# Rope sides in tiles of 128 partitions, interleaved row transfers and new orders in an attention layer

## The chip, the core and the metric

The kernel runs on one core of a Trainium2 chip. The metric is device microseconds of one execution, as the median of several runs. Beside it stands one execution that the hardware profiler recorded. The engines are PE (matmul; PEld is its weight load), DVE (vector), ACT (scalar), POOL and SP, which here only issues DMAs.

## The reference

One transformer layer on x of 8 x 256 x 256 in float32, with 16 heads of 16 channels:

```python
qkv = layernorm(x) @ w_qkv + b_qkv               # per head: q, k, v
q = q * cos + rotate_half(q) * sin               # the names are swapped: cos holds sines
k = k * cos + rotate_half(k) * sin
logits = where(causal, q @ k.T / sqrt(16), -9e15)
x = x + softmax(logits) @ v @ w_o + b_o
scale = mean(abs(weight)); w_t = clip(round(weight / scale), -1, 1) * scale
x = x + layernorm(x) @ w_t.T + bias
```

`rotate_half` puts the negated second half of a head's 16 channels (side 1) in front of its first half (side 0).

## The kernel before

**Stages of a batch.** Each of the 8 batches goes through the same steps. `first_statistics` (DVE), `deviation` (POOL) and `first_normalise` (ACT) make the normalised x. PE transposes it into `a0_ps`; ACT and DVE split it into a rounded part `xn_h` and a rest `xn_l`. `qk_project(z, s)` multiplies it with the columns of q and k, as three products of such parts, into two PSUM banks. `rope_products` (DVE, lines 804 to 818) multiplies that with the two tables into `rope_c` and `rope_s`, `rope_sum` (POOL, line 255) adds them into `roped`, `high_parts` (ACT, line 550) rounds the sum into `parts`, and `low_parts` (DVE, line 261) puts the rest beside it. SP then moves `parts` into `qk_rows` (line 279), where the channels of a head stand on partitions, as the operands of the scores.

**Layout of q and k.** A heads' parity r has its own half of the 128 partitions of `qk_rows`. `qk_columns` sorts the columns by r, then q or k, then side, channel and pair of heads, so a product's 128 partitions are both sides of one parity. `rotate_half` swaps the sides, and therefore each `rope_s` is made by two instructions of 64 partitions, one for each side, that read one half and write the other. A half of `qk_rows` has 48 rows of products (16 channels times three: high by high, high by low, low by high), three constant rows of a strip mask and two rows for the maxima: 51 rows go into `scores`, 53 into `scores_t`. The transfer of one part writes 16 rows of one half, three partitions apart.

**Scores.** `scores(a, m)` (PE) fills two banks, `maxima` (DVE) reduces them, and the next group waits for both maxima. The maxima of a batch are split, transposed and moved into the last rows of `qk_rows`. `scores_t` then makes transposed scores with the maxima taken off, `exps` (ACT) and `causal` (POOL) make the probabilities and `values` (PE) the outputs. Transposes, the projection, a second normalisation and the ternary linear layer follow.

**Order.** Nothing schedules at run time: each engine runs a list of calls written out by hand, in order, and semaphores make it wait. A wait holds up all that stands behind it on its engine. `qk_rows` has three buffers (SLOTS). `parts` has one: `high_parts(z, r)` waits until all six transfers of batch z - 1 have landed. The constant rows of the three buffers are moved first, by six transfers of `spare_r` (line 270).

## Time and profile before

| what | before |
|---|---|
| median of 3 runs (lowest, highest) | 259.22 us (259.1, 260.18) |
| the profiled execution | 257.38 us |
| its span, from first to last instruction | 255.3 us |
| PE, PEld busy | 197.3, 151.6 us |
| DVE, ACT, POOL busy | 173.6, 108.6, 111.9 us |
| mean granted TensorE clock | 0.872 |
| DMA of `parts` into `qk_rows` | 48 of 256 KB, median 6.7 us from issue to landing |

Busy time is the union of an engine's instructions. A matmul's end is modelled, so PE is not at its peak where it is busy. The granted clock is a share of full speed.

### The profile page before, as it was taken

How to read it: one execution, taken by the hardware profiler on the slowest of the kernel's cores; microseconds unless marked ns; L12 is line 12 of the kernel's file. 1: busy time of each engine (PE TensorE's matmuls, PEld its weight loads, DVE VectorE, ACT ScalarE, POOL GpSimd, SP SyncE). 2: the span in 40 equal slices, each digit the busy share in tenths (PEclk: the TensorE clock that was granted, in tenths of full speed). 3: DMA queues.
4: the chain of work that ended last, by engine and by line, in shares of the span. 5: the costliest groups of instructions: out<-in, count | busy, mean ns of one | idle time of the engine just before them, and what ended most of it. 6: DMA issues, size and time to landing. Idle time of an engine off the chain costs nothing.

```text
span 255.3 us, 4850 instructions
## 1 busy us (share of the span) xinstructions
PE 197.3 (77%) x1850; PEld 151.6 (59%) x1850; DVE 173.6 (68%) x381; ACT 108.6 (43%) x204; POOL 111.9 (44%) x203
## 2 busy tenths in 40 slices
PE   5093836865988849999895989639889999996964
PEld 1062734744855538768664887429667786773732
DVE  0669648799798996999996469925987676130321
ACT  3233104025164253687147414623457475855110
POOL 1464042222654054569436107721567574938040
PEclk9779785597795985999999689956999999998899
DMA  6952968904917800493176011950198101010001
GB/s 242 310 152 63 133 73 124 123 2 103 131 24 143 108 4 1 87 130 39 46 158 91 3 41 47 141 69 0 43 153 103 47 3 47 2 44 0 12 29 41
DMA packets 15638, 19.88 MB, mean 78 GB/s; under 512 B 1512, under 2 KB 10856, under 8 KB 15616
## 3 DMA queue, kind: packets, MB, share of 16 engines
q1 hardware_dynamic: 15328, 18.80, 42.0%
q10 hardware_dynamic: 288, 0.79, 0.8%
q8 instruction: 14, 0.23, 0.4%
q14 instruction: 8, 0.07, 0.1%
HBM read 4.15 MB, written 2.10 MB: 24 GB/s over the span
## 4 chain that ended last, share of the span: by engine, by line
PE 32%; DVE 29%; DMA 17%; issue 8%; POOL 5%; ACT 4%; SPq 3%; POOLq 0%; DVEq 0%; ACTq 0%
DMA qk_rows<-parts 14%; DVE rope_s L817 9%; DVE neg_max L836 9%; PE a_ps L1105 6%; PE c_ps L1211 5%; DVE rope_c L814 4%; DVE parts L261 4%; PE score_ps L1143 4%; PE pv_ps L1192 4%; PE scoret_ps L1168 3%; PE score_ps L1137 3%; SPq L279 2%; ACT probs L558 2%; DMA v_bias<-in_b_v 2%; POOL probs L395 2%
## 5 line engine op out<-in xcount | busy, mean ns | idle before, releaser
L836 DVE TENSOR_REDUCE neg_max<-score_ps 128x2 f32<-128x512 f32 (+1 forms) x96 | 61.6, 683 | 21.5 <-PE score_ps L1143 20.9
L558 ACT ACTIVATE probs<-scoret_ps 128x512 f32<-128x512 f32 x96 | 52.2, 598 | 32.9 <-PE scoret_ps L1168 32.8
L395 POOL TENSOR_SCALAR_AFFINE_SELECT probs<-probs 128x256 f32<-128x256 f32 (+1 forms) x96 | 45.8, 499 | 39.6 <-ACT probs L558 38.4
L255 POOL TENSOR_TENSOR roped<-rope_c,rope_s 128x512 f32<-128x512 f32 x16 | 20.6, 1288 | 42.0 <-DVE rope_s L817 42.0
L1137 PE MATMUL score_ps<-tri_bf,ident_bf 64*128 64x128 bf16 (+1 forms) x96 | 17.7, 268 | 23.7 <-DVE neg_max L836 12.5
L817 DVE SCALAR_TENSOR_TENSOR rope_s<-a_ps,qk_bias,const 64x256 f32<-64x256 f32 x64 | 31.0, 484 | 0.9
L1143 PE MATMUL score_ps<-qk_rows 51*128 51x128 f32 (+1 forms) x256 | 30.3, 343 | 0.0
L1168 PE MATMUL scoret_ps<-qk_rows 53*128 53x256 f32 (+1 forms) x256 | 27.3, 313 | 3.9 <-ACT probs L558 2.6
L1192 PE MATMUL pv_ps<-probs,v 128*32 128x128 f32 (+1 forms) x512 | 26.6, 348 | 2.7 <-POOL probs L395 2.7
L550 ACT CAST parts<-roped 128x512 fp32r<-128x512 f32 x16 | 9.9, 619 | 43.1 <-POOL roped L255 31.4
L1168 PEld LDWEIGHTS scoret_ps<-qk_rows 53*128 53x128 f32 x256 | 19.0, 196 | 11.7 <-ACT probs L558 5.2
L1137 PEld LDWEIGHTS score_ps<-tri_bf,ident_bf 64*128 64x128 bf16 x96 | 5.8, 99 | 32.3 <-DVE neg_max L836 15.4
L1105 PE MATMUL a_ps<-xn_h,wqk_h 128*128 128x256 f32 x64 | 22.8, 357 | 2.0 <-DVE xn_l L865 2.0
L1143 PEld LDWEIGHTS score_ps<-qk_rows 51*128 51x128 f32 x256 | 22.5, 231 | 0.5
L1192 PEld LDWEIGHTS pv_ps<-probs,v 128*32 128x32 f32 x512 | 14.7, 113 | 11.7 <-POOL probs L395 3.5
L1105 PE MATMUL a_ps<-xn_h,wqk_l 128*128 128x256 f32 x64 | 20.9, 327 | 0.0
L1105 PE MATMUL a_ps<-xn_l,wqk_h 128*128 128x256 f32 x64 | 20.8, 325 | 0.0
L814 DVE SCALAR_TENSOR_TENSOR rope_c<-a_ps,qk_bias,const 128x256 f32<-128x256 f32 x32 | 15.4, 483 | 7.6 <-PE a_ps L1105 7.1
L412 POOL TENSOR_TENSOR x_bias<-x,linear_bias 128x512 f32<-128x512 f32 x8 | 10.2, 1280 | 21.6 <-DVE x L874 21.6
L261 DVE TENSOR_TENSOR parts<-roped,parts 128x256 fp32r<-128x256 f32 x32 | 15.9, 544 | 3.5 <-ACT parts L550 3.4
L1105 PEld LDWEIGHTS a_ps<-xn_h,wqk_h 128*128 128x128 f32 x64 | 15.3, 239 | 4.4 <-issue 3.9
L1211 PE MATMUL c_ps<-wf_t,xn_t 128*128 128x256 f32 x64 | 17.5, 420 | 0.2 <-ACT xn_t L592 0.2
(89 smaller groups left out, 355.6 us busy)
## 6 DMA issues: line engine op xcount, KB each, us to landing
qk_rows<-parts SPq DMA_DIRECT2D x48, 256.0 KB, 6.7
xs<-in_x SPq DMA_DIRECT2D x8, 256.0 KB, 5.8
out_y<-xs SPq DMA_DIRECT2D x8, 256.0 KB, 2.2
wqkv<-in_w_qkv ACTq DMA_DIRECT2D x2, 384.0 KB, 3.9
qk_rows<-spare_r SPq DMA_DIRECT2D x6, 80.0 KB
const<-in_consts SPq DMA_DIRECT2D x1, 256.0 KB, 4.5
wo<-in_w_o SPq DMA_DIRECT2D x1, 256.0 KB, 4.9
wf<-in_w_f SPq DMA_DIRECT2D x1, 256.0 KB, 5.2
```

Source lines behind the costliest of these rows:

```text
L261: last = eng.tensor_tensor(parts[:, r, slot, :], roped[:, r, w], parts[:, r, 3 * w, :].bitcast(F32), ALU.subtract)
L395: nc.gpsimd.affine_select(out=blk, in_=blk, compare_op=ALU.is_ge, fill=0.0, base=0, pattern=[[0, blk.shape[1]], [1, P]], channel_multiplie ...
L558: nc.scalar.activation(probs[n // 6][:, n % 6, :], scoret_ps[n % 2][:], ACT.Exp, scale=HD ** -0.5).then_inc(exp_done, 1)
L814: nc.vector.scalar_tensor_tensor(rope_c[:, r, w], src, bias, cos, ALU.add, ALU.mult)
L817: last = nc.vector.scalar_tensor_tensor(rope_s[to, r, w], src[of], bias[of], sin[of], ALU.add, ALU.mult)
L836: nc.vector.tensor_reduce(neg_max[a % 2][:, t, r, pairs.start:pairs.stop], score_ps[r][:].rearrange("p (h k) -> p h k", k=keys), AX.X, ALU ...
L1105: last = mm(dst, wpart[:, c, cols], xpart[:, c, :], start=c == 0 and xpart is xn_h and wpart is wqk_h, stop=c == C - 1 and xpart is xn_l)
L1137: mm(diagonal, (ident_bf if i == r else swap_bf)[rows, :], tri_bf[rows, 0:len(pairs), :], start=i == 0, stop=False, skip_group_check=True)
L1143: last = mm(dst[:, i * keys:(i + 1) * keys], rows[:, 0, t * P:(t + 1) * P], rows[:, 1, 0:keys], start=False, stop=u == pairs[-1], skip_gro ...
L1168: last = mm(dst[:, i * width:(i + 1) * width], rows[:, 1, t * P:(t + 1) * P], rows[:, 0, t * P:S], start=True, stop=True)
L1192: last = mm(pv_ps[VW * i:VW * (i + 1), base + t * P:base + S], v[c % SLOTS][:, t, 4 * g + i, :], src, start=t == 0, stop=t == 1)
L1211: last = mm(c_ps[:, cols], src_t[:, c, t * P:(t + 1) * P], w[:, c, :], start=c == 0, stop=c == C - 1)
```

## The change

The columns of q and k are sorted by side first. A product's 128 partitions are then one side of both parities, `rope_products(z, s)` makes `rope_c` of side s and `rope_s` of the other side with one instruction each, and the sign of `rotate_half` goes from the table into `rope_sum` (a subtraction for side 0). A sum of either side needs the products of both. `low_parts` becomes one instruction for q and k together; for side 0 it moves to POOL from batch 1 on, and the sum of side 1 of batch 0 moves to DVE. A row transfer carries one side: 16 rows, 8 in each half, eight partitions apart. The rows 6 and 7 of every eight stay for constants, so the constant source grows from 40 partitions of 512 values to 128 of 1024, a constant transfer from 80 to 256 KB, and `scores` reads 62 rows, `scores_t` 64. The low transfers read two parts that don't lie side by side. The constant source is copied by ACT instead of POOL. All engines get a new order.

```diff
-BELOW = PROD
-MAXROW = PROD + S // STRIP - 1
-ROWS_IN = MAXROW + 2
+APART = 8
+SPARE = 6
+MAXROW = ROWS - 2
...
-        MOVED = (HIGH, slice(0, 2), slice(2, 4))
+        HIGH, LOW = slice(0, 4, 3), slice(1, 3)
+        MOVED = (HIGH, slice(0, 3, 2), slice(1, 4, 2))
+        FIRST_ROW = ((0, 4, 1), (5, 2, 3))
...
-            wait(eng, rope_mul, 2 * z + r + 1)
-            wait(eng, low_made[r], z)
-            eng.tensor_tensor(roped[:, r], rope_c[:, r], rope_s[:, r], ALU.add).then_inc(rope_made[r], 1)
+            wait(eng, rope_mul, 2 * z + 2)
+            wait(eng, low_made[s], z)
+            eng.tensor_tensor(roped[:, s], rope_c[:, s], rope_s[:, s], ALU.add if s else ALU.subtract).then_inc(rope_made[s], 1)
...
-            for w, slot in ((1, LOW_K), (0, LOW_Q)):
-                last = eng.tensor_tensor(parts[:, r, slot, :], roped[:, r, w], parts[:, r, 3 * w, :].bitcast(F32), ALU.subtract)
-            last.then_inc(low_made[r], 1)
+            eng.tensor_tensor(parts[:, s, LOW, :], roped[:, s], parts[:, s, HIGH, :].bitcast(F32),
+                              ALU.subtract).then_inc(low_made[s], 1)
...
-                for r in range(2):
-                    sp.dma_start(qk_rows[i][ROWS * r + BELOW:ROWS * r + ROWS_IN].bitcast(F32),
-                                 spare_r[:].bitcast(F32)).then_inc(const_rows_in[i], 16)
+                for j in range(APART - SPARE):
+                    sp.dma_start(qk_rows[i][SPARE + j::APART].bitcast(F32),
+                                 spare_r[:, j].bitcast(F32)).then_inc(const_rows_in[i], 16)
...
-                sp.dma_start(qk_rows[z % SLOTS][ROWS * r + part:ROWS * r + PROD:GROUPS].bitcast(F32),
-                             parts[:, r, MOVED[part], :].bitcast(F32)).then_inc(rows_in[z % SLOTS], 16)
+                sp.dma_start(qk_rows[z % SLOTS][FIRST_ROW[s][part]::APART].bitcast(F32),
+                             parts[:, s, MOVED[part], :].bitcast(F32)).then_inc(rows_in[z % SLOTS], 16)
...
-                    for side in range(2):
-                        of, to = (slice(ROWS * i, ROWS * (i + 1)) for i in (side, 1 - side))
-                        last = nc.vector.scalar_tensor_tensor(rope_s[to, r, w], src[of], bias[of], sin[of], ALU.add, ALU.mult)
+                    last = nc.vector.scalar_tensor_tensor(rope_s[:, 1 - s, w], src, bias, sin, ALU.add, ALU.mult)
...
-            scores(0, 0)
-            xn_transpose(2, rope_mul, 4)
...
+            qk_project(2, 0, v_made, 2)
+            qk_project(2, 1, xnl_made, 3)
             scores(0, 0)
...
-    r, w, side, i, u = np.meshgrid(range(2), range(2), range(2), range(HALF), range(PAIRS), indexing="ij")
+    side, w, r, i, u = np.meshgrid(range(2), range(2), range(2), range(HALF), range(PAIRS), indexing="ij")
```

What the orders come to is shown at three places. The first is the start of DVE's list, before: `v_bias_cols` is the copy of the value bias, `stats` and `mean_var` the statistics of x, `wqk_l` the low part of the weights, and the casts make masks.

```order
L824 COPY v_bias_cols<-v_bias 128x256
L743 BN_STATS stats<-xs 128x6 x2
L746 BN_AGGR mean_var<-stats 128x2 x2
L754 TENSOR_TENSOR wqk_l<-wqkv,wqk_h 128x512 x2
L765 CAST ident_bf<-const 128x128
L766 CAST ident_r<-const 128x128
```

The same place in the change, down to the copy:

```order
L750 BN_STATS stats<-xs 128x6 x2
L753 BN_AGGR mean_var<-stats 128x2 x2
L761 TENSOR_TENSOR wqk_l<-wqkv,wqk_h 128x512
L772 CAST ident_bf<-const 128x128
L773 CAST ident_r<-const 128x128
L776 CAST swap_bf<-const 128x64
L777 CAST tri_bf<-const 64x256
L776 CAST swap_bf<-const 128x64
L777 CAST tri_bf<-const 64x256
L766 TENSOR_TENSOR wv_l<-wqkv,wv_h 128x512
L761 TENSOR_TENSOR wqk_l<-wqkv,wqk_h 128x512
L750 BN_STATS stats<-xs 128x6 x2
```

The copy of the value bias, which waits for a load, moved from the front to behind the second batch's statistics (two rows below the last one shown).

The second place is DVE's list around the products of batch 6, before, from the maxima between its two parities; `x` is a residual sum and `neg_max` a maximum.

```order
L836 TENSOR_REDUCE neg_max<-score_ps 128x2 x2
L814 SCALAR_TENSOR_TENSOR rope_c<-a_ps,qk_bias,const 128x256
L817 SCALAR_TENSOR_TENSOR rope_s<-a_ps,qk_bias,const 64x256 x2
L814 SCALAR_TENSOR_TENSOR rope_c<-a_ps,qk_bias,const 128x256
L817 SCALAR_TENSOR_TENSOR rope_s<-a_ps,qk_bias,const 64x256 x2
L874 TENSOR_TENSOR x<-c_ps,x_bias 128x512
L261 TENSOR_TENSOR parts<-roped,parts 128x256 x2
L836 TENSOR_REDUCE neg_max<-score_ps 128x2 x2
L261 TENSOR_TENSOR parts<-roped,parts 128x256 x2
```

In the change, from the last products of batch 6 on; `xs` is the layer's output.

```order
L823 SCALAR_TENSOR_TENSOR rope_c<-a_ps,qk_bias,const 128x256
L824 SCALAR_TENSOR_TENSOR rope_s<-a_ps,qk_bias,const 128x256
L843 TENSOR_REDUCE neg_max<-score_ps 128x4 x2
L893 TENSOR_TENSOR xs<-c_ps,x_bias 128x512
L843 TENSOR_REDUCE neg_max<-score_ps 128x4 x2
L843 TENSOR_REDUCE neg_max<-score_ps 128x2 x2
L261 TENSOR_TENSOR parts<-roped,parts 128x512
```

The eight products of a batch now stand in one row, and one low part of 512 is left of four of 256, behind three pairs of maxima.

The third place is ACT's list around the first `exps`, before: `max_t` is the copy of the transposed maxima, `parts` a high part (of batch 2 above the `exps`, of batch 3 below), `xn` a normalised x.

```order
L544 COPY max_t<-a_ps 32x256
L564 CAST xn_h<-a_ps 128x512
L550 CAST parts<-roped 128x2x256
L568 ACTIVATE xn<-xs,shift,rstd 128x256 x2
L558 ACTIVATE probs<-scoret_ps 128x512 x8
L550 CAST parts<-roped 128x2x256
```

In the change, where both rows of `parts` are those of batch 3:

```order
L574 ACTIVATE xn<-xs,shift,rstd 128x256 x2
L550 COPY max_t<-a_ps 32x256
L556 CAST parts<-roped 128x2x256
L564 ACTIVATE probs<-scoret_ps 128x512 x2
L556 CAST parts<-roped 128x2x256
L564 ACTIVATE probs<-scoret_ps 128x512 x2
```

The high parts of batch 3 moved from behind eight `exps` to in front of them and between them.

## Rows read from the trace of the kernel before

**Rows 1.** Windows: stretch, length, busy of PE, PEld, DVE, ACT, POOL; PEclk, DMA, GB/s.

```profile
0.00:37.80 37.80, 18.78 (x96) 13.70 (x96) 21.25 (x52) 9.12 (x16) 13.17 (x27) 0.84 0.69 165
37.80:141.00 103.20, 82.78 (x834) 65.49 (x834) 90.03 (x195) 46.63 (x88) 45.73 (x83) 0.84 0.54 81
102.00:128.00 26.00, 23.84 (x266) 19.07 (x264) 25.11 (x55) 15.66 (x30) 16.50 (x30) 1.00 0.52 74
141.00:199.00 58.00, 48.55 (x471) 38.54 (x467) 41.18 (x84) 27.08 (x52) 26.27 (x44) 0.85 0.42 66
199.00:255.30 56.30, 47.22 (x456) 33.91 (x454) 21.13 (x50) 25.76 (x49) 26.67 (x50) 0.96 0.07 25
```

**Rows 2.** Chain of waits, 141 to 172 us: start, length, what.

```profile
149.80 0.48 DVE rope_c L814
...
162.52 0.55 SPq L279
...
163.12 7.93 DMA qk_rows<-parts
...
171.10 0.61 PE score_ps L1137 x4
```

**Rows 3.** Chain of waits, first 40 us.

```profile
3.64 4.51 DMA v_bias<-in_b_v
...
27.92 9.79 DMA qk_rows<-parts
...
37.84 0.61 PE score_ps L1137 x4
```

**Rows 4.** Windows of line 817 alone (64-partition products): stretch, length, DVE busy.

```profile
37.80:141.00 103.20, 15.48 (x32) 0.84 0.54 81
141.00:199.00 58.00, 7.74 (x16) 0.85 0.42 66
```

**Rows 5.** Windows of line 261 alone (low parts): stretch, length, DVE busy.

```profile
37.80:141.00 103.20, 7.66 (x20) 0.84 0.54 81
141.00:199.00 58.00, 5.69 (x8) 0.85 0.42 66
```

**Rows 6.** Timeline of DVE, 23 to 27 us: start, busy, line, operation.

```profile
23.45 1.83 DVE L261 TENSOR_TENSOR parts<-roped,parts 128x256 fp32r<-128x256 f32 x2
25.31 0.69 DVE L865 TENSOR_TENSOR xn_l<-a_ps,xn_h 128x512 fp32r<-128x512 f32 x1
25.92 0.75 DVE L261 TENSOR_TENSOR parts<-roped,parts 128x256 fp32r<-128x256 f32 x2
```

**Rows 7.** The page's groups: the sums; count, busy us, mean ns, idle before.

```profile
L255 POOL TENSOR_TENSOR roped<-rope_c,rope_s 128x512 f32<-128x512 f32 x16 | 20.6, 1288 | 42.0 <-DVE rope_s L817 42.0
```

**Rows 8.** Windows as in rows 1: loads, constant rows, one transfer, queued transfers.

```profile
0.00:13.00 13.00, 3.59 (x8) 1.04 (x8) 4.28 (x17) 4.12 (x6) 3.48 (x11) 0.84 0.86 278
16.20:20.20 4.00, 2.64 (x23) 2.43 (x21) 3.50 (x10) 0.00 (x0) 1.51 (x5) 1.00 0.31 66
23.75:25.15 1.40, 0.45 (x4) 0.21 (x2) 1.40 (x2) 0.70 (x2) 1.25 (x1) 1.00 0.76 187
31.50:35.50 4.00, 1.77 (x13) 1.48 (x12) 3.45 (x8) 0.00 (x0) 1.64 (x2) 1.00 1.07 125
```

**Rows 9.** Line 305 in the first microsecond: the load of batch 0's x.

```profile
L305 SPq DMA_DIRECT2D xs<-in_x x1: 448/448/448, 0.8 to 0.8; - x1
...
DMA to landing us min/median/max: 3.7/3.7/3.7
```

**Rows 10.** The page's DMA part.

```profile
HBM read 4.15 MB, written 2.10 MB: 24 GB/s over the span
```

**Rows 11.** Line 279 from 22 to 23 us: the first high move, alone in its queue.

```profile
L279 SPq DMA_DIRECT2D qk_rows<-parts x1: 662/662/662, 22.5 to 22.5; - x1
...
DMA to landing us min/median/max: 3.9/3.9/3.9
```

**Rows 12.** Chain of waits, 45 to 56 us: twelve matmuls of `qk_project` of batch 2.

```profile
46.55 2.86 PE a_ps L1105 x12
```

More of the change, by code:

```diff
@@ L644, in _ @@
             o_copy(1, 0)
+            exps(2, 0)
+            second_normalise(0)
+            o_copy(1, 1)
             xn_high(5)
-            high_parts(4, 1)
-            exps(2, 0)
-            first_normalise(6)
+            xn2_t_copy(0)
+            v_copy(4)
             exps(2, 1)
-            o_copy(1, 1)
             exps(2, 2)
-            second_normalise(0)
+            attn_t_copy(1)
             exps(2, 3)
-            v_copy(4)
-            xn2_t_copy(0)
+            o_copy(2, 0)
@@ L669, in _ @@
             exps(3, 2)
-            xn2_t_copy(1)
+            exps(3, 3)
+            max_t_copy(4)
             attn_t_copy(2)
-            exps(3, 3)
-            v_copy(5)
             exps(3, 4)
             high_parts(6, 0)
-            max_t_copy(4)
+            o_copy(3, 0)
+            high_parts(6, 1)
             exps(3, 5)
-            high_parts(6, 1)
+            o_copy(3, 1)
+            second_normalise(2)
             xn_high(7)
-            o_copy(3, 0)
             exps(4, 0)
-            o_copy(3, 1)
+            xn2_t_copy(2)
@@ L1259, in _ @@
             scores(1, 2)
-            qk_project(3, 0, maxt_made, 1)
+            scores_t(0, 1)
             scores(1, 3)
-            scores_t(0, 1)
-            qk_project(3, 1, xnl_made, 4)
             scores_t(0, 2)
@@ L1313, in _ @@
[L1313 to L1328 removed]
+            qk_project(5, 0, v_made, 5)
@@ L1329, in _ @@
+            scores(3, 5)
+            scores_t(2, 2)
+            qk_project(5, 1, attn_made, 3)
+            attn_transpose(1)
+            scores_t(2, 3)
+            scores(4, 0)
             values(2, 0)
             values(2, 1)
-            scores(4, 4)
+            scores_t(2, 4)
+            scores(4, 1)
+            maxima_transpose(3, rope_mul, 11)
+            xn_transpose(6, rope_mul, 12)
+            scores_t(2, 5)
+            scores(4, 2)
+            ternary_linear(0)
+            scores(4, 3)
@@ L1332, in _ @@
             scores_t(3, 0)
+            attn_project(1)
             values(2, 2)
             values(2, 3)
+            v_project(5, maxt_made, 4)
+            scores(4, 4)
             scores_t(3, 1)
+            o_transpose(2, xnl_made, 7)
+            xn2_transpose(1)
+            scores_t(3, 2)
             scores(4, 5)
-            o_transpose(2, xnl_made, 7)
-            scores_t(3, 2)
-            scores(5, 0)
-            xn2_transpose(1)
-            attn_transpose(2)
-            scores_t(3, 3)
@@ L1355, in _ @@
+            ternary_linear(1)
+            scores(5, 1)
+            scores_t(3, 4)
             values(3, 0)
             values(3, 1)
-            scores_t(4, 0)
-            scores(5, 4)
+            scores(5, 2)
+            scores_t(3, 5)
+            attn_project(2)
+            scores(5, 3)
             values(3, 2)
             values(3, 3)
+            xn_transpose(7, rope_mul, 14)
+            v_project(6, maxt_made, 5)
+            scores(5, 4)
+            scores_t(4, 0)
+            xn2_transpose(2)
@@ L1361, in _ @@
+            scores(5, 5)
             scores_t(4, 1)
-            scores(5, 5)
             o_transpose(3, xnl_made, 8)
+            qk_project(7, 0, v_made, 7)
             scores_t(4, 2)
+            qk_project(7, 1, attn_made, 7)
             scores(6, 0)
+            scores_t(4, 3)
+            maxima_transpose(5, rope_mul, 15)
             attn_transpose(3)
-            scores_t(4, 3)
-            qk_project(7, 0, v_made, 7)
-            xn2_transpose(2)
-            qk_project(7, 1, attn_made, 7)
@@ L1371, in _ @@
             ternary_linear(2)
-            maxima_transpose(5, rope_mul, 15)
             scores(6, 1)
             scores_t(4, 4)
+            attn_project(3)
+            scores(6, 2)
+            scores_t(4, 5)
             values(4, 0)
             values(4, 1)
-            scores_t(4, 5)
-            scores(6, 2)
-            attn_project(3)
             scores(6, 3)
```

435 lines of the change are left out of this document (208 added, 227 removed).

## The prediction

> **What bounds the kernel now.** I first cut the span into four stages at three starts of `scores` and read the busy time of each engine in each [rows 1]: 37.8 us until the first score, 103.2 us in which batches 0 to 4 get their scores, 58.0 us for batches 5 and 6, and 56.3 us for batch 7 and the end. In the second stage DVE works 90.0 of 103.2 us (87%) and PE 82.8 (80%): DVE leads, PE is close behind. In the third DVE falls to 41.2 of 58.0 while PE keeps 48.6: something else is waited for. The chain of waits of that stage names it [rows 2]: the rope products of batch 6 start at 149.80, the last low rows are issued at 162.52, land 7.93 us after that wait, and the scores of batch 6 start at 171.10, that is 21.3 us from the first product to the first score. In the first stage the chain begins with a load of 1 KB that holds up DVE until 8.15 us and ends with rows of batch 0 that land at 37.71 [rows 3]. In the fourth stage the products and low parts of all batches are done: the counts of stages two and three, 32 + 16 products and 20 + 8 low parts [rows 4, 5], with the first stage's 16 and 4, are all there are, so the change has little to take there.
>
> **Rope products and low parts on DVE.** A product of 64 partitions costs 0.484 us (15.48 us for 32) [rows 4]. The change makes one of 128 partitions out of two of 64; products of 128 partitions stand in the same chain at 0.48 [rows 2], so I take the same time. That is 4 instructions less of 12 per batch, 1.94 us: 7.7 us in stage two, 3.9 in stage three. Two low parts of 256 become one of 512, and one of each two goes to POOL from batch 1 on. The nearest row for 512 elements is `xn_l` with 0.69 us [rows 6]. Stage two has 20 low parts, 7.66 us [rows 5]; five of 0.69 take their place: 4.2 us less. Stage three: 5.69 less 2 x 0.69, 4.3 us less. The price: POOL gets seven operations of some 1.29 us [rows 7], about 9 us, and a DVE operation with two SBUF inputs beside one of POOL takes longer: a pair of low parts took 1.83 us while POOL summed, and 0.75 without [rows 6]. The same pairing returns in the new order, with one operation on each side; 0.5 to 1 us per batch, which lies beside the DMA of the high rows. The Trainium skill says so too (SBUF — State Buffer, "Who interferes with whom": a VectorE instruction with two SBUF inputs contends with a GpSimd one that reads SBUF); by it the two low parts of a batch run one behind the other, which is what these rows show, and the sum stays as it is.
>
> **The sums wait for both sides.** Now the sum of r needs six products, 3.0 us; afterwards either sum needs all eight of the batch, 3.9 us. This lies on the path of the rows, and is in the walk below.
>
> **The row transfers.** All six of a batch move 256 KB, before and after. A transfer alone took 1.40 us (187 GB/s); with others queued behind and before it 125 GB/s, 2.1 us each; the constant rows, five neighbouring partitions of one half, 66 GB/s [rows 8]. So rows that stand closer run slower. The new ones stand eight apart in both halves, further apart than any in these rows; but the low moves become pieces of 1 KB where they had 2 KB. No row shows this pattern. From below I have the lone transfer's 1.40, from above 2.1, and beyond it the 4.0 us at 66 GB/s; I take 1.4, because its pieces are 1 KB too. The Trainium skill (SBUF — State Buffer, "Door 1: The DMA port swizzle") counts ports: both patterns reach 8 of 16, the old one with up to three of its sixteen rows on one port, the new one with two on each. At its 27.2 GB/s for a port that gives, as an estimate, 1.8 us before and 1.2 after; the queued 2.1 us fits that, the lone 1.40 us does not.
>
> **Stage one.** x of batch 0 lands at 0.8 + 3.7 = 4.5 us [rows 9], but DVE stands in front of its statistics until 8.15 us for `v_bias` [rows 3]. The new order takes statistics first: 3.6 us earlier. Products take 3.9 instead of 5.8. Against this the constant rows grow from 0.48 to 1.57 MB (six of 80 KB, then six of 256) in the same queue ahead of the rows of batch 0, and their source from 80 to 512 KB. The loads read 4.15 MB [rows 10] and ran at 278 GB/s [rows 8]; they end at about 15 us, and 432 KB more takes them to 16.6. Then 6 constant transfers and 6 of batch 0, 12 x 1.4 = 16.8, and 1.2 us from the last packet to the landing (22.5 + 3.9 less 25.15) [rows 8, 11]: 34.6 us. The new order also puts `qk_project` of batch 2 and the ternary weights in front of the first score; PE and DVE come out at about the same time by that. First score at 35 instead of 37.8: 2.8 us gained. With 1.2 us per transfer it is up to 5 us, with 2.1 it is 43.0, 5.2 us lost.
>
> **Stage two.** Moved to stage one: two `qk_project` at 2.86 us [rows 12], 5.7 us of PE; on DVE seven operations of 512 elements (five of the ternary weights, their sum, one `xn_l`), 4.8 us at 0.69. DVE: 90.0 - 7.7 - 4.2 - 4.8 = 73.3; at its present share of 0.87 that needs 84 us. PE: 82.8 - 5.7 = 77.1; at its present 0.80 it needs 96 us, at the best share of a stretch, 23.84 of 26.00 [rows 1], 84 us. So PE is next late. I take 88: 15 us gained, bounds 7 and 19. ACT takes a new order here: the first `exps` now stand behind `high_parts(3, 0)`, which wait for the rows of batch 2. With 1.4 us per transfer a batch of rows takes 11.6 us from landing to landing (2.0 for two high parts and issues, 8.4, 1.2), so these land at about 34.6 + 23.2 = 58 us. `scores_t` of batch 0, which the `exps` read, start only after all scores and maxima of that batch; I count no loss, and a longer wait there belongs to rival 2.
>
> **Stage three.** The walk from first product to first score: products 3.9, sum 1.3, high part 0.6, issue to packet 1.3 (22.5 to 23.75), transfers 8.4, landing 1.2: 16.7; with one pair of maxima between, 17.5 to 18, against 21.3. Two of these walks lie in the stage, 3.7 us each, 7.4. What is late next is PE: 48.6 us at 0.92 need 53. I take 52: 6 us gained, bounds 0 and 10.
>
> **Sum.** 2.8 + 15 + 6 = 23.8 us off a span of 255.3: 231.5. The profiled execution took 257.38, 2.1 us more than its span: 233.6. The median of the runs stands 0.7% above the profiled one (259.22 to 257.38): 235.
>
> **Rivals.**
> 1. *The row transfers are no faster* (2.1 us), so that the change doesn't do there what its new rows are made for. For it: six still queue one behind the other, and the low moves are cut into 1 KB pieces. Against it: the lone transfer, which has the same pieces. The first score comes 5.2 us later, stage three gains 2, stage two its 15, since 15.8 us from landing to landing stays below the 17.6 us between batches (88 / 5): 255.3 - 11.8 = 243.5, run time 247. The number of ports alone, 8 of 16 before and after (the Trainium skill, SBUF — State Buffer, "Door 1: The DMA port swizzle"), would give this one.
> 2. *PE or the in-order queues take over at today's shares.* For it: PE is at 0.80 and 0.84 in stages two and three already, with a clock of 0.84 and 0.85; less DVE time only makes DVE wait. Against it: in 102 to 128 us PE reaches 0.92 beside a DVE at 0.97 [rows 1]. Stage one 0, two 7, three 0: 248.3, run time 252.
> 3. *Slower than before: the new row pattern is slow*, as the constant rows are. With t us per transfer the first score is at 17.8 + 12t, each batch follows after 3.2 + 6t, and the end is 56 us behind the eighth [rows 1]: 96 + 54t. It exceeds 255.3 from t = 2.95; at 4.0 it is 312, run time 316. For it: 66 GB/s has been seen in this very tile. Against it: those were five rows side by side on one half.
> 4. *All bounds at their good ends*: 5 + 19 + 10: 221, run time 225 or a little less.
>
> **How the numbers follow.** Forecast 0.57; rows no faster 0.18; shares of today 0.14; slow rows 0.06; all good 0.05. With stage two at one of its bounds the forecast is 231 to 243; rivals 1 and 2 reach to 252, rival 4 to 224. A range of 222 to 251 leaves out most of rival 3, half of rival 2 and the edges: under 2 in 10. Faster by over 0.5% (which is about what a measurement of this kernel can tell from no change) are all but rival 3 and some worse mix of 1 and 2: 0.90; within 0.5%: 0.03; slower: 0.07.
>
> **What would show it.** Products: 64 of 128 partitions at 0.48 us, DVE busy for some 22 us less in all. Rows: the landing times of a burst 1.4 us apart, not 2.1; the median to landing under 6 us. Stage one: statistics at about 4.6 us, the first score at 33 to 37. Stages two and three: PE over 0.88 busy, DVE under it, and few waits of `scores` for rows. Wrong it is if the first score comes after 40 us, if `scores` still wait for rows in the last three batches, or if PE stays at 0.80 with DVE idle: then the orders of the queues, which I cannot price from these rows, decide.

## The result and the profile after

The change takes the kernel from 259.16 us (median of four runs, 256.62 to 260.18) to 221.21 us (220.12 to 224.49): a ratio of 0.853, 95% interval 0.845 to 0.862. The ratio leaves out the run of 224.49 us, which is a slow one, 2.0% above the fastest. The profiled execution took 221.26 us with a span of 219.2. The sign was right, the forecast of 235 was 13.8 us too high, and 221.2 lies just under the range's lower end of 222.

The stages after, cut at the same three starts of `scores` as before (those of batches 0, 5 and 7), with the columns of [rows 1]:

```profile
0.00:33.00 33.00, 21.30 (x126) 16.33 (x127) 22.62 (x58) 11.07 (x19) 15.26 (x30) 1.00 0.93 235
33.00:121.90 88.90, 77.06 (x822) 62.21 (x824) 73.51 (x155) 45.91 (x88) 49.74 (x83) 0.88 0.46 94
121.90:160.40 38.50, 37.33 (x433) 29.60 (x434) 30.75 (x65) 23.25 (x46) 27.17 (x42) 1.00 0.48 99
160.40:219.20 58.80, 49.81 (x475) 35.95 (x474) 21.23 (x50) 28.23 (x54) 28.05 (x53) 0.93 0.07 24
```

And the kernel before, cut at exactly these starts (the cuts of [rows 1] lie up to 0.7 us later):

```profile
0.00:37.80 37.80, 18.78 (x96) 13.70 (x96) 21.25 (x52) 9.12 (x16) 13.17 (x27) 0.84 0.69 165
37.80:140.30 102.50, 82.12 (x822) 64.85 (x822) 90.03 (x195) 46.63 (x88) 45.73 (x83) 0.84 0.55 82
140.30:198.30 58.00, 48.50 (x468) 38.56 (x470) 41.18 (x84) 26.61 (x52) 25.62 (x42) 0.85 0.42 66
198.30:255.30 57.00, 47.92 (x466) 34.52 (x466) 21.13 (x50) 26.23 (x50) 27.33 (x51) 0.96 0.07 25
```

| stage | before | after | gained | forecast |
|---|---|---|---|---|
| to the first score | 37.8 | 33.0 | 4.8 | 2.8 |
| scores of batches 0 to 4 | 102.5 | 88.9 | 13.6 | 15 |
| scores of batches 5 and 6 | 58.0 | 38.5 | **19.5** | **6** |
| batch 7 and the end | 57.0 | 58.8 | -1.8 | 0 |
| span | 255.3 | 219.2 | 36.1 | 23.8 |

The span missed by 12.3 us, and stage three alone by 13.5. PE now works 37.33 of its 38.50 us (97%) at full granted clock. The page's busy lines and the shares of the chain show the bound passing to PE; on the page before, the chain was 32% PE, 29% DVE and 17% DMA:

```profile
PE 185.5 (85%) x1850; PEld 144.1 (66%) x1850; DVE 148.1 (68%) x327; ACT 108.5 (49%) x205; POOL 120.2 (55%) x208
...
PE 54%; DVE 13%; POOL 12%; DMA 7%; issue 7%; ACT 5%; SPq 2%; POOLq 0%; ACTq 0%
```

The chain of the first 40 us (start, length, what) is to be set beside [rows 3, 9]: it begins with x instead of `v_bias`, and rows are still its last link.

```profile
0.79 3.81 DMA xs<-in_x
4.62 0.75 DVE stats L750 x2
...
23.53 9.34 DMA qk_rows<-parts
32.88 0.14 issue
33.01 0.40 PE score_ps L1138 x4
```

Three windows of DMA, in the row transfers of batch 1, in the constant rows, and in the rows of batch 2, are to be set beside [rows 8]; the last two columns are the DMA share and GB/s:

```profile
36.00:42.00 6.00, 4.71 (x30) 3.93 (x28) 5.08 (x12) 1.03 (x2) 1.88 (x2) 0.62 1.14 210
18.00:24.00 6.00, 4.14 (x33) 3.72 (x32) 5.15 (x11) 3.21 (x6) 1.55 (x1) 1.00 1.08 207
47.00:52.00 5.00, 5.00 (x38) 4.40 (x36) 3.94 (x11) 0.00 (x0) 0.00 (x0) 0.62 1.10 200
```

256 KB (262,144 bytes) at 200 to 210 GB/s are 1.25 to 1.31 us for a transfer in a queue, where before it was 125 GB/s and 2.1 us. The constant rows, now eight apart too, run at 207 instead of 66 GB/s. The new rows are further apart and in both halves at once; no run changes one of these without the other, so which of them makes the rows faster stays open.

The products (line 824) and low parts (line 261), with durations in ns as minimum/median/maximum, are to be set beside [rows 4 to 6]:

```profile
L824 DVE SCALAR_TENSOR_TENSOR rope_s<-a_ps,qk_bias,const x32: 471/474/476, 14.9 to 143.5; 128x256 f32<-128x256 f32 x32
```

```profile
L261 DVE TENSOR_TENSOR parts<-roped,parts x9: 677/685/1069, 20.2 to 147.6; 128x512 fp32r<-128x512 f32 x9
L261 POOL TENSOR_TENSOR parts<-roped,parts x7: 1270/1271/1279, 33.7 to 146.5; 128x512 fp32r<-128x512 f32 x7
```

### The profile page after: what moved, and what is told of

Same layout as the page of the kernel before. It is cut to its first block, busy times and chain, and to the rows that moved or that the text cites. A ratio compares the mean times of both kernels' runs of the same rounds, so it can differ in the third digit from the quotient of the medians.

```text
span 219.2 us, 4794 instructions
## 1 busy us (share of the span) xinstructions
PE 185.5 (85%) x1850; PEld 144.1 (66%) x1850; DVE 148.1 (68%) x327; ACT 108.5 (49%) x205; POOL 120.2 (55%) x208
## 4 chain that ended last, share of the span: by engine, by line
PE 54%; DVE 13%; POOL 12%; DMA 7%; issue 7%; ACT 5%; SPq 2%; POOLq 0%; ACTq 0%
PE c_ps L1212 11%; PE a_ps L1106 7%; PE pv_ps L1193 7%; PE scoret_ps L1169 6%; PE score_ps L1144 5%; DVE neg_max L843 5%; DMA qk_rows<-parts 4%; PE a_ps L1118 4%; PE score_ps L1138 4%; POOL probs L393 4%; PE c_ps L1052 2%; PE a_ps L1203 2%; POOL roped L256 2%; ACT probs L564 2%; DVE rope_s L824 2%
## 5 line engine op out<-in xcount | busy, mean ns | idle before, releaser
L843 DVE TENSOR_REDUCE neg_max<-score_ps 128x2 f32<-128x512 f32 (+1 forms) x96 | 61.5, 682 | 16.0 <-PE score_ps L1144 15.3
L393 POOL TENSOR_SCALAR_AFFINE_SELECT probs<-probs 128x256 f32<-128x256 f32 (+1 forms) x96 | 46.4, 502 | 32.8 <-ACT probs L564 31.4
L1169 PE MATMUL scoret_ps<-qk_rows 64*128 64x256 f32 (+1 forms) x256 | 26.0, 304 | 2.6 <-ACT probs L564 1.8
L1193 PE MATMUL pv_ps<-probs,v 128*32 128x128 f32 (+1 forms) x512 | 25.5, 336 | 2.9 <-POOL probs L393 2.7
L1144 PE MATMUL score_ps<-qk_rows 62*128 62x128 f32 (+1 forms) x256 | 27.7, 317 | 0.0
L1169 PEld LDWEIGHTS scoret_ps<-qk_rows 64*128 64x128 f32 x256 | 18.9, 194 | 7.9 <-ACT probs L564 3.9
L1106 PE MATMUL a_ps<-xn_h,wqk_h 128*128 128x256 f32 x64 | 20.3, 317 | 2.8 <-DVE xn_l L872 2.8
L1144 PEld LDWEIGHTS score_ps<-qk_rows 62*128 62x128 f32 x256 | 20.0, 205 | 0.2
L1106 PE MATMUL a_ps<-xn_l,wqk_h 128*128 128x256 f32 x64 | 19.0, 297 | 0.0
L410 POOL TENSOR_TENSOR x_bias<-x,linear_bias 128x512 f32<-128x512 f32 x8 | 10.2, 1277 | 13.8 <-DVE x L881 13.8
L823 DVE SCALAR_TENSOR_TENSOR rope_c<-a_ps,qk_bias,const 128x256 f32<-128x256 f32 x32 | 15.3, 477 | 3.6 <-PE a_ps L1106 3.6
L1212 PE MATMUL c_ps<-wo,attn_t 128*128 128x256 f32 x64 | 15.9, 391 | 0.7 <-ACT attn_t L594 0.5
L1106 PEld LDWEIGHTS a_ps<-xn_h,wqk_h 128*128 128x128 f32 x64 | 13.2, 207 | 4.7 <-issue 3.5
L1138 PE MATMUL score_ps<-tri_bf,swap_bf 64*128 64x128 bf16 (+1 forms) x96 | 16.0, 252 | 0.0
L603 ACT COPY o_t<-pv_ps 128x512 f32<-128x512 f32 x16 | 9.3, 584 | 13.1 <-PE pv_ps L1193 13.1
```

The costliest lines, as they stand in the source:

```text
L393: nc.gpsimd.affine_select(out=blk, in_=blk, compare_op=ALU.is_ge, fill=0.0, base=0, pattern=[[0, blk.shape[1]], [1, P]], channel_multiplie ...
L410: nc.gpsimd.tensor_tensor(x2_bias[:], x2[:], spread(linear_bias[:, 1], 1, T), ALU.add).then_inc(x2_bias_made, 1)
L823: nc.vector.scalar_tensor_tensor(rope_c[:, s, w], src, bias, cos, ALU.add, ALU.mult)
L843: nc.vector.tensor_reduce(neg_max[a % 2][:, t, r, pairs.start:pairs.stop], score_ps[r][:].rearrange("p (h k) -> p h k", k=keys), AX.X, ALU ...
L1106: last = mm(dst, wpart[:, c, cols], xpart[:, c, :], start=c == 0 and xpart is xn_h and wpart is wqk_h, stop=c == C - 1 and xpart is xn_l)
L1138: mm(diagonal, (ident_bf if i == r else swap_bf)[rows, :], tri_bf[rows, 0:len(pairs), :], start=i == 0, stop=False, skip_group_check=True)
```

## The experiments

In each, the kernel before ran on the same chip; ratios are to it.

**Layout and orders apart.** Theory: the layout (fewer DVE instructions, faster rows) gives the gain. Rivals: the orders give it; or they need each other. The first kernel has the new orders of all engines and the old layout:

```diff
-        FIRST_ROW = ((0, 4, 1), (5, 2, 3))
...
+        MOVED = (HIGH, slice(0, 2), slice(2, 4))
...
-                    last = nc.vector.scalar_tensor_tensor(rope_s[:, 1 - s, w], src, bias, sin, ALU.add, ALU.mult)
+                    for side in range(2):
+                        of, to = (slice(ROWS * i, ROWS * (i + 1)) for i in (side, 1 - side))
+                        last = nc.vector.scalar_tensor_tensor(rope_s[to, r, w], src[of], bias[of], sin[of], ALU.add, ALU.mult)
```

> The new orders of all engines with the layout of before: products in halves, row transfers three rows apart in one half, two low parts of 256 for each parity, 80 KB constants. Theory A (the gain needs the cheaper products and the faster rows, since the new orders put ACT's and POOL's work behind them): 245 to 262 us, first score after 40 us, DVE busy about 170 us. Theory B (the orders alone carry the gain; products and rows were off the path): 222 to 235 us.

Measured: 257.87 us, ratio 0.9925 (0.9885 to 0.9965). The profiled one of its ten executions took 890.3 us and shows nothing of the others, so the rows come from one more run.

> The new orders with the old layout once more, for its profile: 258 us. By the theory that both layout and orders are needed, with the old layout the new orders lose in stage two what they gain at the start: the first score at 35 to 37 us, DVE over 0.85 busy in the stage of batches 0 to 4, which takes 100 us or more, and a granted clock under 0.9 in it. By the rival that the new orders are bad at one place only, one wait of over 5 us on rows or on exponentials stands out.

Measured: 261.2 us in one run, 3.3 us over the median above; its first score comes at 38.0 us, later than expected. Stages two and three (columns of [rows 1]):

```profile
38.00:148.40 110.40, 89.27 (x823) 70.56 (x822) 84.25 (x175) 44.66 (x86) 50.18 (x88) 0.77 0.52 76
148.40:198.00 49.60, 40.85 (x433) 31.51 (x434) 37.56 (x76) 24.45 (x48) 27.64 (x46) 0.92 0.53 83
```

Stage three is 8.4 us shorter than before, stage two 7.9 us longer. DVE is busy 76% there, less than expected, while the clock is 0.77: the loss is not DVE's load alone. No wait of PE for rows is longer than 3.9 us, so no single place stands out as the rival has it.

The second kernel has the new layout and the lists of before; only the sum, high and low part of side 0 of batch 4 stand beside those of side 1, since either sum now needs both (the sum in POOL's list, against the kernel before):

```diff
-            rope_sum(4, pool, 0)
             causal(1, 2)
...
+            rope_sum(4, pool, 0)
             rope_sum(4, pool, 1)
```

> The new layout (products of 128 partitions, rows eight apart, one low part of 512) with the orders of before; only the sum, the high and the low part of side 0 of batch 4 are put beside those of side 1, since a sum now needs both products. Theory A (DVE time and rows were what batches waited for): 232 to 243 us, DVE busy about 152 us, landings in a burst 1.3 us apart. Theory B (without new orders the time freed on DVE turns into waiting): 248 to 257 us.

Measured: 239.56 us, ratio 0.9225 (0.9162 to 0.9287). Stage three:

```profile
129.70:181.00 51.30, 46.38 (x468) 37.34 (x470) 36.44 (x76) 26.91 (x53) 26.64 (x45) 0.90 0.34 75
```

So the orders alone bring about 2 us, the layout alone 20, both 38: neither explains the result by itself. The layout alone gains 6.7 us in stage three, about what the prediction gave the whole change there (6).

**What DVE time and row time are worth in the new order.** The products of `rope_s` are cut into halves of 64 partitions again; nothing else changes:

```diff
-                    last = nc.vector.scalar_tensor_tensor(rope_s[:, 1 - s, w], src, bias, sin, ALU.add, ALU.mult)
+                    for half in range(2):
+                        of = slice(ROWS * half, ROWS * (half + 1))
+                        last = nc.vector.scalar_tensor_tensor(rope_s[of, 1 - s, w], src[of], bias[of], sin[of], ALU.add, ALU.mult)
```

> The changed kernel with each rope_s product made by two instructions of 64 partitions again: 32 DVE instructions and 15 us of DVE time more, nothing else. If DVE still bounds stage two, about 10 us more (231 us); if PE has become the bound, as 77.1 of 88.9 us in stage two and 37.3 of 38.5 us in stage three say, 2 to 5 us more (223 to 226 us).

Measured: 243.63 us, ratio 0.9376 (0.9313 to 0.9440): 22.4 us over the changed kernel for 18.2 us of DVE (166.3 for 148.1 busy), more than either theory expected. From the first scores of batch 0 to those of batch 3, the changed kernel first, then this one:

```profile
33.00:83.70 50.70, 41.41 (x400) 33.01 (x401) 41.48 (x91) 23.05 (x44) 25.61 (x43) 0.80 0.48 96
```

```profile
35.00:98.70 63.70, 46.86 (x401) 37.13 (x400) 50.77 (x105) 22.23 (x42) 28.62 (x46) 0.71 0.36 75
```

13.0 us more for 9.3 us of DVE; the same 400 matmuls take PE 5.5 us longer at a lower clock. That the lower clock is what makes the loss larger than the DVE time isn't shown by this run.

The next kernel adds three transfers of 256 KB per batch into an unused buffer, one behind the second high transfer and one in front of each pair of low ones:

```diff
+            def extra(z, i):
+                wait(sp, scratch_in, 48 * (z - 1))
+                sp.dma_start(scratch[3 * (z % 2) + i::APART].bitcast(F32),
+                             spare_r[:, 0].bitcast(F32)).then_inc(scratch_in, 16)
```

> The changed kernel with three more transfers of 256 KB a batch into a scratch tile, between those of the rows, so that a batch's rows take about 11.7 us in the queue, as six at 2.0 us did before, and not 7.8. If the rows are hidden after the first score, only that comes later by 3.9 us: 225 us. If the gain of stage three came from faster rows, its waits come back: 230 us or more.

Measured: 237.21 us, ratio 0.9149 (0.9083 to 0.9214), 16.0 us more. PE's waits (us in all, times, longest) show where. First the changed kernel, whose only wait of `scores` for rows is that of the first score (its wait for the maxima's rows was one of 0.8 us), then this one:

```profile
PE score_ps L1138 <- DMA qk_rows<-parts: 2.6, 1, 2.6
```

```profile
PE score_ps L1149 <- DMA qk_rows<-parts: 10.3, 4, 5.8
PE scoret_ps L1180 <- DMA qk_rows<-max_t: 5.0, 1, 5.0
```

The rows are hidden only because they are short: with 3.9 us more of them per batch, `scores` wait for rows three more times (4.5 us in all, beside the 5.8 of the first score), and `scores_t` wait for the maxima's rows for 4.2 us more once. The first score is 3.9 us later, stage two 6.9 us longer, and stage three only 3.4:

```profile
132.70:174.60 41.90, 37.45 (x432) 29.58 (x434) 30.08 (x63) 24.34 (x48) 28.03 (x44) 1.00 0.63 135
```

So under the new orders slow rows alone don't bring the 58.0 us of stage three back, and the expectation was right in its time but not in its reason. Products in halves don't either: 42.6 us in the kernel above.

The low parts of side 0 of batches 1 to 7 go back from POOL to DVE:

```diff
-            low_parts(1, pool, 0)
...
+            low_parts(1, dve, 0)
```

> The changed kernel with the low parts of side 0 of batches 1 to 7 on DVE again instead of POOL: seven instructions of 0.69 us more on DVE (4.8 us), seven of 1.27 us less on POOL (8.9 us). Theory A (DVE's time in the stage of batches 0 to 4 counts more than one for one in this order, as with the products in halves, where 18 us of DVE time cost 22 us): 225 to 229. Rival 1 (one for one, in the second stage only): five instructions, 3.4 us, 224 to 225. Rival 2 (POOL and DVE reading SBUF side by side cost as much as the move gave): 219 to 222.

Measured: 221.21 us, ratio 0.8541 (0.8491 to 0.8590). That is the time of rival 2: seven low parts of 0.69 us added 2.9 us to DVE, not 4.8 (151.0 for 148.1 busy), and these cost nothing that can be measured. Part of the difference is one operation on `max_parts`, 343 ns in the mean here and 513 in the changed kernel. DVE time is not worth the same everywhere. A likely reason, not tested, is that the products stand ahead of all six transfers, the low parts behind the high ones.

**The start.** First, the copy of `v_bias` in front of the statistics again:

```diff
+            value_bias()
             first_statistics(0)
```

> The changed kernel with one edit: the copy of the value bias, which waits for a load, stands first on DVE again, in front of the first statistics, as it did before the change. Theory A (the start is held up by the DMA of weights, constant rows and rows of batch 0, which lie beside this wait): statistics of batch 0 start about 4 us later, at 8 to 9 us, and the first score less than 1.5 us later: 221 to 223. Rival (the prediction's own account, in which the statistics are the head of the chain of the start): all of the 3.6 us come back, 225 or more.

Measured: 223.50 us, ratio 0.8641 (0.8598 to 0.8683), between the two. The statistics start 4.1 us later (8.7), the first score 1.7 later (34.7), the scores of batch 3 3.9 later (87.6). Of the 3.6 us that the prediction counted, about half shows at the first score; the rest lies beside other work there. Second, the constant rows of two buffers behind the rows of batch 0:

```diff
-            load_rows(2)
             load_rows(0)
-            load_rows(1)
             move_high(0, 0)
...
             move_low(0, 1)
+            load_rows(1)
+            load_rows(2)
```

> The changed kernel (221.2 us) with the constant rows of two of the three buffers moved behind the row transfers of batch 0: SP issues the two constant transfers of buffer 0, the six transfers of batch 0, and then the four other constant transfers. Theory A (the start is held up by DMA: the last rows of batch 0 land at 32.9 us and the first score follows at 33.0): four transfers of 1.25 us leave the queue ahead of batch 0, so the first score comes up to 5 us earlier, until PE or DVE are late themselves; some 2 to 4 us in the end, 217 to 219. Rival (PE and DVE are as late as the rows at that point, or the time is given back where batch 1 waits for its constant rows): 220 to 223.

Measured: 220.15 us, ratio 0.8497 (0.8445 to 0.8549): the first score at 31.4 instead of 33.0, and a time that can't be told from the changed kernel's. That is what the rival expected, but not for its first reason: rows are still the last link in front of the first score (7.50 us of DMA, landed at 31.29). The constant rows held 1.6 us of the start; behind them the transfers of batch 0 themselves decide, which can't begin before their parts are made.

**The numbers of the rows.** Six other first rows, all eight apart:

```diff
-        FIRST_ROW = ((0, 4, 1), (5, 2, 3))
+        FIRST_ROW = ((0, 1, 2), (3, 4, 5))
```

> The changed kernel with another numbering of the rows: the six transfers of a batch start at rows 0, 1, 2 (side 0) and 3, 4, 5 (side 1) of every eight, where the changed kernel has 0, 4, 1 and 5, 2, 3. All else is the same. Theory A (what makes a transfer fast is that its 16 rows stand eight apart in both halves; which of the six comes when doesn't matter): landings of a queued burst 1.2 to 1.4 us apart as before, 220 to 223. Rival (a transfer runs beside its neighbour in the queue, and the two must lie on rows of different parity or different fours to do so): landings 1.6 to 2.1 us apart, first score 2 to 5 us later, 226 to 236.

Measured: 223.81 us, ratio 0.8618 (0.8548 to 0.8687), which overlaps the changed kernel's. From issue to landing:

```profile
DMA to landing us min/median/max: 3.3/5.0/10.5
```

The changed kernel has 3.2/5.1/9.3, and the run with 31 extra matmuls below, with the old numbers, has a longest of 10.5 too. Queued transfers are no slower by the median, so which of the six comes when doesn't matter to them; whether the 2.6 us are more than chance stays open.

**Whether PE's work in stage three was a floor.** The prediction took it as one. In the kernel before, PE waits for rows in front of the first scores of batch 5 and of batch 6 (start, length, what; in brackets the wait), and then the clock is at half:

```profile
140.34 0.28 PE L1137 MATMUL score_ps<-tri_bf,ident_bf 64*128 64x256 bf16 x1 [2.58 <-DMA qk_rows<-parts]
...
171.10 0.39 PE L1137 MATMUL score_ps<-tri_bf,ident_bf 64*128 64x256 bf16 x1 [3.90 <-DMA qk_rows<-parts]
```

```profile
144.00:146.00 2.00, 2.00 (x7) 1.62 (x6) 1.29 (x2) 0.54 (x2) 0.46 (x2) 0.50 0.04 8
...
172.00:174.00 2.00, 2.00 (x14) 1.48 (x12) 1.48 (x4) 0.47 (x1) 0.00 (x0) 0.50 0.00 0
```

With the edit below it gets 32 extra matmuls of zeros into a bank that is free at that time, in front of the first scores of batch 5 (10), its last (6) and the first of batch 6 (16), where PE waits:

```diff
+            warm(10, x2_made, 2)
             scores(5, 0)
...
+            warm(6, x2_made, 3)
             scores(5, 5)
...
+            warm(16, x2_made, 3)
             scores(6, 0)
```

> The kernel before with 32 extra matmuls of zeros at three places of stage three: 10 in front of the first scores of batch 5, 6 in front of its last and 16 in front of the first of batch 6, where PE stood 2.6, 1.5 and 3.9 us. This asks whether the 48.5 us that PE was busy there was a floor, as the prediction had it. Theory A (it was not: after the waits the granted clock was 0.50 from 142.5 to 149.5 and from 166 to 176, and the same matmuls took up to twice as long: eight of the projection 3.71 us where they take 1.92 elsewhere): the granted clock of that stage rises from 0.85 to 0.93 or more, PE's busy time without the extra ones falls to 42 to 45 us, and the projection of batch 6 comes earlier; 254 to 257 us. Rival (PE's time there is what it is; rows and DVE set the stage): 259 to 261 and the stage at 58 us or more.

Measured: 254.24 us, ratio 0.9812 (0.9734 to 0.9891). The kernel before is about 5 us faster with more to do. Stage three of this kernel, to set beside the row of 58.00 us above:

```profile
142.50:194.90 52.40, 47.45 (x487) 35.91 (x488) 41.16 (x84) 26.23 (x51) 25.57 (x42) 1.00 0.46 73
```

The chain at the same place, in the kernel before and then here (a projection and half of a `qk_project`):

```profile
144.08 3.71 PE c_ps L1211 x8
147.79 1.99 PE a_ps L1105 x12
```

```profile
145.48 1.92 PE c_ps L1217 x8
147.40 1.45 PE a_ps L1111 x12
```

The 22 extra ones that lie in this stage take 4.9 us, so PE's own work is 42.5 us instead of 48.5: 6.0 us of that "floor" were the lower of the two clock levels, 1.2 instead of 2.4 GHz, after PE had waited. The Trainium skill (TensorE: Matmul & The Clock Gate, "HAM oscillation — how this bites in real kernels") says that waits for DMA between bursts drop the next matmuls to the lower clock. These rows agree: waits of 2.58 and 3.90 us stood in front of the stretches at 0.50, and with matmuls in the waits the stage ran at 1.00.

The same on the new layout under the old orders, 16 extra matmuls in stage three:

```diff
+            warm(7, x2_made, 3)
             v_project(6, maxt_made, 5)
...
+            warm(9, x2_made, 3)
             scores(6, 0)
```

> The new layout under the old orders (239.6 us) with 16 extra matmuls of zeros in stage three: 7 where PE waits 2.0 us before the value projection of batch 6, and 9 where it waits 2.1 us before the scores of batch 6. Stage three of that kernel took 51.3 us at a granted clock of 0.90, against 38.5 at 1.00 in the changed kernel. If the clock is most of that difference, stage three falls to 40 to 45 us and the time to 230 to 234; if it is the smaller part and the new orders carry the larger one (their PE works 97% of the stage, on 35 instructions less), stage three falls to 47 to 50 us at a clock of 1.00, and the time to 236 to 238.5. If the clock is only a symptom, 239 to 241.

Measured: 239.76 us, ratio 0.9237 (0.9179 to 0.9295), no gain in all, which is the time that was expected if the clock is only a symptom. The stage did what was expected if the new orders carry the larger part, 48.2 us:

```profile
130.90:179.10 48.20, 45.52 (x482) 35.38 (x486) 35.92 (x74) 26.24 (x52) 26.43 (x44) 1.00 0.36 79
```

The other stages of this execution are 2.8 us longer and take it back, 1.6 of it behind stage three. By the stage alone, and one execution of each kernel, full clock is worth 3.1 of the 12.8 us between 51.3 and 38.5; the new orders carry the other 9.7. About half of that is work that they do in another stage (42.2 us of PE here, 37.3 in the changed kernel).

**The clock in stage two of the changed kernel.** 31 extra matmuls of zeros where PE waits between 30 and 60 us:

```diff
+            warm(9)
             scores(0, 0)
...
+            warm(6)
             scores(0, 4)
```

> The changed kernel with 31 extra matmuls of zeros into a bank that nothing reads until the values of batch 0 overwrite it, put into eight places between 30 and 60 us where PE stood waiting for rows, maxima or exponentials. All the rest of the work stays. Each takes 0.22 us at full clock (twelve of the same form took 2.75 us near the end of the kernel before and after), 7 us of PE in all. Theory A (idle stretches of PE pull the granted clock to half, and the slower matmuls after them cost time: from 44 to 51 and from 58 to 65 us the granted clock is 0.50 and PE 90% busy): with PE filled the clock stays higher there, the scores of batch 3 start at 79 to 82 us instead of 83.7, and the run takes 217 to 219.5 although PE has more to do. Rival (the clock there is a symptom, DVE's 73.5 us and the row transfers set the pace; the extra matmuls only cost): 221 to 226.

Measured: 219.81 us, ratio 0.8482 (0.8419 to 0.8545), between the two expectations; the interval overlaps the changed kernel's, so the time doesn't settle it. The stretch from batch 0 to batch 3, beside 50.70 us at 0.80 above:

```profile
35.00:82.50 47.50, 40.19 (x419) 29.52 (x423) 41.16 (x91) 22.98 (x44) 25.57 (x43) 0.96 0.51 102
```

The clock is higher, as theory A has it, and the stretch 3.2 us shorter. But it starts 2.0 us later, with rows that land later, so the scores of batch 3 come only 1.2 us earlier. From an earlier start it isn't as short: in the last kernel below it takes 50.30 us at 0.90, with 27 such matmuls.

The same with the products in halves, 46 extra matmuls:

```diff
+            warm(8)
             xn_transpose(4, rope_mul, 8)
+            warm(3)
             scores(1, 1)
```

> The kernel with the products in halves (243.6 us) with 46 extra matmuls of zeros in ten waiting places of PE between 30 and 70 us, some 10 us of PE time. Theory A (of the 22.4 us that 16 to 18 us of extra DVE time cost, the part above one for one, and the granted clock of 0.79 in stage two, come from PE's idle stretches): the clock of stage two rises toward 0.88, the scores of batch 3 start at 92 to 96 us instead of 98.7, 237 to 241 us. Rival (DVE alone is the bound of that kernel, and the clock is a symptom): the scores of batch 3 at 98 us or later, 243 or more.

The stretch, beside 63.70 us at 0.71 above:

```profile
38.90:97.60 58.70, 47.95 (x437) 34.19 (x439) 49.26 (x103) 21.09 (x42) 26.74 (x44) 0.86 0.35 74
```

Measured: 242.07 us, ratio 0.9330 (0.9232 to 0.9429), outside both expectations and not to be told from 243.63 us. The stretch is 5.0 us shorter at a higher clock, but the first score comes 3.9 us later, with 1.89 us of the extra matmuls right in front of it in the chain, so the scores of batch 3 come only 1.1 us earlier. At most 5.0 of the 13.0 us that the halves cost in this stretch were the clock; the other 8.0 us stand near the 9.3 us of DVE time.

**All that helped, together.** Constant rows late, 27 extra matmuls between 30 and 60 us, and 24 instead of 8 at the start, where PE stands idle before the first x is normalised:

```diff
-            busy_start(8)
+            busy_start(24)
```

> The changed kernel with three edits that the earlier runs point to: the constant rows of two buffers behind the rows of batch 0, 27 extra matmuls of zeros where PE waits between 30 and 60 us, and 24 instead of 8 of them at the very start, where PE stands idle from 4.95 to 9.81 us (in some executions the granted clock is 0.50 from 8.9 to 15.1 us after that, in others 1.00). Theory A (idle PE costs clock, and the DMA of the constant rows holds up the first score): first score at 31 to 32 us, scores of batch 3 at 79 to 81.5, span 214 to 216, time 216 to 218.5. Rival (the gains of the single edits are within what one execution differs from the next): 219.5 to 222, the same as the changed kernel in this job.

> The changed kernel itself, unedited, for a comparison on the same chip with the run that carries three edits: 220 to 222.5 us by every theory.

Measured: 216.76 us, ratio 0.8346 (0.8300 to 0.8391); the changed kernel beside it 221.13, ratio 0.8551 (0.8509 to 0.8593). This version beats both kernels, the changed one by 4.4 us (2.0%), as theory A expected. Its first score comes at 31.1 us, the scores of batch 3 at 81.4:

```profile
0.00:31.10 31.10, 25.34 (x146) 17.73 (x148) 22.60 (x58) 11.08 (x19) 15.24 (x30) 1.00 0.90 235
31.10:81.40 50.30, 42.40 (x419) 30.91 (x422) 41.27 (x92) 22.81 (x44) 25.53 (x43) 0.90 0.55 105
```

The second stretch of the changed kernel beside it:

```profile
33.10:84.70 51.60, 41.90 (x402) 32.59 (x404) 41.67 (x91) 22.94 (x44) 25.65 (x43) 0.77 0.47 94
```

In these two executions 2.0 us are gained up to the first score and 1.3 in the stretch with the extra matmuls. How much each of the three edits brings isn't shown: the late constant rows alone and 31 extra matmuls alone can't be told from the changed kernel by their times.

## Why the prediction was right or wrong

**Products and low parts: right.** 0.474 us for 0.484, low parts 0.685 on DVE for 0.69, 1.271 on POOL for 1.29. DVE fell by 25.5 us where some 22 were meant; 73.5 us in stage two for 73.3. The pairing with POOL, priced at 0.5 to 1 us per batch, was rarer than that: of the nine low parts on DVE one took 1.07 us, at 109.79 us beside POOL's low part from 109.03, and the median is 0.685.

**Transfers: right, a little better.** 1.25 to 1.31 us for 1.4, inside 1.2 to 2.1; the nearest row was the right one. The Trainium skill (SBUF — State Buffer, "Door 1: The DMA port swizzle") gave the prediction an estimate of 1.2 us by ports, which these rows agree with. Rivals 1 and 3, rows no faster or slower, fall. The kernel with three more transfers shows that rival 1's wait was real: with them `scores` wait for rows again, mostly at the first score and in stage two.

**Stage one: right within 2 us.** Statistics at 4.62 for 4.6; the first score at 33.0 for 35, by the faster transfers (twelve at 1.28 us for 1.4 are 1.4 us). The sum went by the DMA queue, and with four constant transfers out of it the first score came 1.6 us earlier, so the queue was the last to be ready, by about that much. The statistics, 4.1 us earlier, are worth 1.7 us at the first score.

**Stage two: right in length, partly by chance.** 88.9 us for 88. PE's 77.06 us for 77.1 came about otherwise than I had it: I took `qk_project` of batch 2 out, but that of batch 6 came in, and the count of matmuls stayed at 822. What fell is the mean time of one, 99.9 to 93.7 ns, with the clock from 0.84 to 0.88: 5.1 us in all. PE is busy 87%, not the 88% that I asked for.

**Stage three: the step that failed.** "What is late next is PE: 48.6 us at 0.92 need 53." Three things in that term moved. (a) The 48.6 us were measured at a granted clock of 0.85, after waits that the change removes: at full clock the same work is 42.5 us (the kernel before with matmuls in its waits) or 42.2 (the layout alone with matmuls in its waits: 45.5 less 3.3 for these). (b) The new order takes the `qk_project` of one batch, eight matmuls of `scores_t` and four transposes out of the stage (433 instructions for 468, and one record more or less at the edges; PE's new list has the 24 matmuls of `qk_project` of batch 6 in front of the first scores of batch 5): 37.3 us. The list of moves in the prediction stopped at batch 2, but each later batch stands earlier too. (c) The rows of batches 5 and 6 are there when PE comes to them: before it waited 2.58 and 3.90 us for them, now not at all, and it works 97% instead of 92%. At 0.92, 42.4 us need 46.1 and 37.3 need 40.5; at 0.97 it is 38.5. So of 53 to 38.5, the clock is 6.9 us, the moved work 5.6, the share 2.0. These are parts of the mis-sized term, worked out from the rows; what the clock alone gave a stage three in a run is 5.6 us in the kernel before (58.0 to 52.4) and 3.1 with the new layout under the old orders. The moved work isn't saved: its `qk_project` went into stage two, where PE's work stayed at the forecast 77.1 us because the clock rose there as well. By that estimate most of the 12.3 us by which the span missed is the clock, 6.9 us in stage three and 5.1 in stage two.

**Stage four: right within 2 us.** 58.8 for 56.3 and 57.0; the eight matmuls of `scores_t` came in here, and the clock was 0.93 for 0.96.

**Rival 2** (today's shares stay) fell with stage three; **rival 4**, all bounds good, was nearest with "225 or a little less", and stage three's upper bound of 10 us was itself passed by 9.5. The factor of 0.7% from the profiled execution to the median added about 1.5 us that didn't come: the median is 221.21 us and the profiled execution 221.26.

## What to carry to other kernels

A busy time read under a lowered clock is no floor: read the granted clock of the stretch beside it, and price the work at the clock that it would have without the waits. When every engine gets a new order, count each stage's instructions in both lists, all batches, before its work is summed. Where PE must wait and a bank is free, harmless matmuls in the wait can be faster than none; of the four kernels that got only these, one gained clear of noise, so it has to be measured each time.

## What the runs showed of the hardware

Extra work made the kernel before about 5 us faster. The changed kernel gained 4.4 us with extra work and late constant rows together.

The clock at one place can differ between executions with the same work ahead. Up to 8 us PE did the same in the run with 31 extra matmuls, which stand later, and in the changed kernel, but then (the column behind POOL is the granted clock; first the former):

```profile
6.00:8.00 2.00, 0.00 (x0) 0.00 (x0) 1.94 (x9) 1.10 (x2) 1.82 (x4) 1.00 0.90 318
10.00:12.00 2.00, 2.00 (x8) 1.09 (x7) 0.42 (x1) 1.04 (x2) 1.82 (x6) 0.50 1.08 314
12.00:14.00 2.00, 2.00 (x9) 1.62 (x8) 1.14 (x5) 1.48 (x3) 1.17 (x4) 0.50 1.03 307
```

```profile
6.00:8.00 2.00, 0.00 (x0) 0.00 (x0) 1.94 (x9) 1.05 (x2) 1.82 (x4) 1.00 1.02 341
10.00:12.00 2.00, 2.00 (x8) 1.05 (x7) 0.48 (x1) 1.10 (x2) 1.82 (x6) 1.00 1.07 293
12.00:14.00 2.00, 2.00 (x12) 1.68 (x11) 1.08 (x5) 1.42 (x3) 1.16 (x4) 1.00 1.08 368
```

With the clock at 0.50 the first products start 0.8 us later (15.3 for 14.5), before any of the extra matmuls. The unedited changed kernel, run again, shows it too: a granted clock of 0.90 in stage one for 1.00, and the first products at 15.5. The start of a single execution can differ by that much.
